# Last tile's fused scale and shift on VectorE in token layout, with the tail's logits and combine weights in another order

## The diff under test

For the last tile only, VectorE scales and shifts in token layout, half by half: `scale_y` computes (y - mean) * gf as soon as the statistics are there, and `shift_y` computes that times the inverse deviation, plus betaf, once GpSimd has delivered it. Both scale vectors are loaded for that a second time, broadcast to all 128 partitions, and read with a stride of six words. The transpose of a half waits for its half alone, and ScalarE applies one gelu without scale or shift to each half of 384 columns instead of one to each of six blocks. In the tail, the first part of `slot_logits` is split into its two chunks, of which the second follows the transposes of the last tile, and `row_logits` of the first four tiles moves behind the last projection. The combine weights of these tiles are shifted, exponentiated, divided and transposed later, and the numbers of unused products change.

```diff
+        self.gf_rows, self.betaf_rows = arena.take(P * self.FC), arena.take(P * self.FC)
...
+        self.smalls += [(tile, a[name].rearrange("p c -> (p c)").partition_broadcast(P))
+                        for name, tile in (('gf', self.gf_rows), ('betaf', self.betaf_rows))]
...
-        pe.wait_ge(self.s["y_norm"], t + 1)
+        pe.wait_ge(self.s["y_norm"], t + 1 + (n if t == TILES - 1 else 0))
...
     def fused_gelu(self, act, t, n):
         act.wait_ge(self.s["y_turned"], 2 * t + n + 1)
+        if t == TILES - 1:
+            self.nc.scalar.activation(self.y[:, n * self.HC:(n + 1) * self.HC], self.bank("fused", t, n)[:, 0:self.HC],
+                                      ACT.Gelu).then_inc(self.s["y_gelu"], 1)
+            return
...
+    def by_feature(self, words, half):
+        chunks = slice(half * self.FC // 2, (half + 1) * self.FC // 2)
+        return words.rearrange("q (p c) -> q c p", c=self.FC)[:, chunks, :]
+
+    def scale_y(self, dve, half):
+
+        cols = slice(half * self.HC, (half + 1) * self.HC)
+        y = self.y[:, cols].rearrange("q (c p) -> q c p", p=P)
+        dve.wait_ge(self.s["y_aggr"], TILES)
+        self.nc.vector.scalar_tensor_tensor(out=y, in0=y, scalar=self.yst[:, 0:1], in1=self.by_feature(self.gf_rows, half),
+                                            op0=ALU.subtract, op1=ALU.mult).then_inc(self.s["y_scaled"], 1)
+
+    def shift_y(self, dve, half):
+
+        cols = slice(half * self.HC, (half + 1) * self.HC)
+        y = self.y[:, cols].rearrange("q (c p) -> q c p", p=P)
+        dve.wait_ge(self.s["y_rstd"], TILES)
+        dve.wait_ge(self.s["y_scaled"], half + 1)
+        self.nc.vector.scalar_tensor_tensor(out=y, in0=y, scalar=self.yst[:, 1:2], in1=self.by_feature(self.betaf_rows, half),
+                                            op0=ALU.mult, op1=ALU.add).then_inc(self.s["y_norm"], 1)
...
         if (t := self.tile_at(k, self.NORM_Y)) is not None:
-            self.normalize_y(dve, t)
+            if t == TILES - 1:
+                for half in range(2):
+                    self.scale_y(dve, half)
+                for half in range(2):
+                    self.shift_y(dve, half)
+            else:
+                self.normalize_y(dve, t)
...
-    def slot_logits(self, pe, part):
+    def slot_logits(self, pe, part, chunk):
         first, stop = self.PARTS[part]
         sl, cols = self.ex['sl'], slice(first * P, stop * P)
         pe.wait_ge(self.s["xt_ready"], (stop + 1) // 2)
-        for k, rows in self.CHUNKS:
-            last = self.nc.tensor.matmul(self.lt[:, cols], sl[rows, k, :], self.xt[rows, k, cols], start=k == 0, stop=k == 1)
-        last.then_inc(self.s["lt"], 1)
+        k, rows = self.CHUNKS[chunk]
+        last = self.nc.tensor.matmul(self.lt[:, cols], sl[rows, k, :], self.xt[rows, k, cols], start=k == 0, stop=k == 1,
+                                     skip_group_check=True)
+        if k:
+            last.then_inc(self.s["lt"], 1)
 
...
-FIXED_WORDS, KV_WEIGHT_WORDS, WQ_WORDS, ATTEND_WORDS, LARGE_WORDS = 10784, 3072, 6144, 2766, 26120
+FIXED_WORDS, KV_WEIGHT_WORDS, WQ_WORDS, ATTEND_WORDS, LARGE_WORDS = 10784, 3072, 6144, 4302, 22664
...
                     if k == FUSED:
                         experts.turn(pe, 0)
-                        experts.slot_logits(pe, 0)
+                        experts.slot_logits(pe, 0, 0)
                     if k == LAST_Y:
-                        experts.row_logits(pe, 0)
-                keep_warm(SPARE_FUSED, 10)
+                        experts.slot_logits(pe, 0, 1)
+                experts.row_logits(pe, 0)
+                keep_warm(SPARE_FUSED, 1)
                 experts.turn(pe, 1)
-                experts.slot_logits(pe, 1)
+                keep_warm(SPARE_FUSED, 2)
+                experts.slot_logits(pe, 1, 0)
+                experts.slot_logits(pe, 1, 1)
                 experts.row_logits(pe, 1)
+                keep_warm(SPARE_CONTENTS, 3)
+                experts.turn_dispatch(pe)
                 experts.turn_combine(pe, 0)
-                keep_warm(SPARE_CONTENTS, 4)
-                experts.turn_dispatch(pe)
                 keep_warm(SPARE_LOGITS, 1)
                 experts.gather(pe)
                 experts.turn_combine(pe, 1)
@@ -1685,8 +1724,8 @@
                     if k == FUSED:
                         experts.store_turned(act, 0)
                         experts.store_turned(act, 1)
+                experts.store_turned(act, 2)
                 experts.exp_combine(act, 0)
-                experts.store_turned(act, 2)
                 experts.exp_dispatch(act)
                 experts.exp_combine(act, 1)
                 experts.warm_gelu(act)
@@ -1753,8 +1792,6 @@
                 kv.store_low(dve, 1)
                 for k in range(slot_at(kv.STEPS), att.SLOTS.stop):
                     if k == att.SLOTS.stop - 1:
-                        experts.shift_combine(dve, 0)
-                    if k == LAST_Y:
                         experts.first_maximum(dve)
                     att.vector_slot(dve, k)
                     if k == att.NO:
@@ -1769,10 +1806,11 @@
                         experts.normalize(dve, 0)
                     if k == FUSED:
                         experts.normalize(dve, 1)
-                experts.divide_combine(dve, 0)
                 experts.normalize(dve, 2)
+                experts.shift_combine(dve, 0)
                 experts.maximum(dve)
                 experts.shift_combine(dve, 1)
+                experts.divide_combine(dve, 0)
                 experts.dispatch(dve)
                 experts.divide_combine(dve, 1)
                 experts.rest_of_contents(dve)
```

More of the change, by code:

```diff
@@ L706, in __init__ @@
                  "q_turned phi_done phi_lo_done attended den_done rec_done o_done "
-                 "o_hi_done o_lo_done half_fused fused y_moved y_bn y_aggr y_var y_rstd y_norm "
+                 "o_hi_done o_lo_done half_fused fused y_moved y_bn y_aggr y_var y_rstd y_norm y_scaled "
                  "y_turned y_gelu y_lo_done out_proj h_biased h_done").split()
```

## The computation

```python
fused = jax.nn.gelu(_ln(out @ Wf + bf, gf, betaf), approximate=False)   # _ln(...)*gf + betaf over 768 features
h = h + fused @ Wo + bo

x = layernorm(h);  Xn = l2_normalize(x, axis=-1)
logits = einsum('bmd,dnp->bmnp', Xn, l2_normalize(slot_params, axis=1) * scale)
D = softmax(logits, axis=1)                       # dispatch: over the 640 tokens
C = softmax(logits.reshape(b, m, 32), axis=2)     # combine: over the 32 slots
X_tilde = einsum('bmd,bmnp->bnpd', Xn, D)
H = gelu(X_tilde @ W_down + b_down)               # one expert for each 4 slots
Y = einsum('bnpd,bmnp->bmd', H @ W_up + b_up, C)
h = h + Y
```

## The kernel as it stood

| | us |
|---|---|
| time, median of 3 runs (range) | 357.33 (357.03 to 357.83) |
| the profiled execution: its own time / span of its slowest core | 356.09 / 354.4 |
| spans of the eight cores | 351.0 to 354.4 |
| TensorE busy / VectorE / ScalarE / GpSimd, of the span | 92% / 76% / 76% / 50% |
| chain that ended last: TensorE / VectorE / ScalarE | 68% / 16% / 4% |

### One profiled run, no edit

The page is one execution under the profiler, slowest core; times in us unless marked ns, Lnnn a source line. Parts: engine busy times, 40 slices in busy tenths (PEclk is TensorE's granted clock), DMA queues, the critical chain, the costliest instruction groups (busy, mean ns, idle before and its releaser), DMA issues.

```text
span 354.4 us, 7543 instructions; the slowest of 8 cores (351.0 to 354.4 us)
## 1 busy us (share of the span) xinstructions
PE 326.7 (92%) x2769; PEld 230.1 (65%) x2769; DVE 268.5 (76%) x551; ACT 268.5 (76%) x454; POOL 178.2 (50%) x185
## 2 busy tenths in 40 slices
PE   0899979869997999999999999999999999999996
PEld 0866656648875876666666766676666766664764
DVE  2799999987686886898886879687886879463532
ACT  4999899966738898888889788988899787901440
POOL 4000400025999897886675667466575666330000
PEclk9999999999999999999999999999999999999985
DMA  7999998639300022122321222112141222220001
GB/s 177 310 336 360 291 268 266 192 93 276 126 2 0 4 46 46 26 43 46 46 47 24 44 47 46 37 32 46 37 55 24 44 47 45 46 46 0 0 2 56
DMA packets 41012, 32.61 MB, mean 92 GB/s; under 512 B 34128, under 2 KB 35344, under 8 KB 40720
## 3 DMA queue, kind: packets, MB, share of 16 engines
q1 hardware_dynamic: 40976, 32.14, 34.5%
HBM read 23.77 MB, written 0.49 MB: 68 GB/s over the span
## 4 chain that ended last, share of the span: by engine, by line
PE 68%; DVE 16%; issue 8%; ACT 4%; DMA 1%; POOL 1%; POOLq 0%; SPq 0%; DVEq 0%; ACTq 0%
PE banks L845 33%; DVE large L217 6%; PE banks L808 3%; PE banks L519 3%; DVE large L197 3%; PE banks L420 3%; PE banks L248 3%; PE banks L825 2%; PE banks L826 2%; PE banks L827 2%; PE banks L794 2%; PE banks L795 2%; PE banks L797 2%; PE banks L798 2%; PE banks L796 2%
## 5 line engine op out<-in xcount | busy, mean ns | idle before, releaser
L845 PE MATMUL banks<-large,sources 128*128 128x384 bf16 x720 | 128.6, 331 | 0.8 <-DVE sources L1034 0.8
L930 ACT ACTIVATE sources<-banks,fixed 64x384 f32<-64x384 f32 x160 | 106.7, 667 | 19.9 <-PE banks L808 17.7
L845 PEld LDWEIGHTS banks<-large,sources 128*128 128x128 bf16 x720 | 66.6, 95 | 49.2 <-issue 0.9
L1110 POOL TENSOR_TENSOR sources<-sources 128x384 bf16<-128x384 f32 x80 | 70.1, 879 | 49.6 <-ACT sources L930 49.2
L1103 POOL TENSOR_TENSOR heads<-heads,fixed 128x6 f32<-128x6 f32 x40 | 55.0, 1376 | 10.8 <-DVE heads L995 10.7
L248 PE MATMUL banks<-large 128*128 128x384 bf16 (+1 forms) x228 | 42.5, 341 | 16.5 <-ACT large L179 16.0
L248 PEld LDWEIGHTS banks<-large 128*128 128x128 bf16 (+1 forms) x228 | 25.8, 119 | 29.9 <-issue 16.2
L995 DVE TENSOR_REDUCE heads<-heads 128x6 f32<-128x390 f32 x40 | 22.3, 557 | 27.6 <-ACT heads L917 27.6
L317 POOL TENSOR_TENSOR fixed<-fixed 128x2 f32<-128x2 f32 (+1 forms) x3 | 2.7, 911 | 68.3 <-DVE fixed L332 68.3
L656 POOL TENSOR_TENSOR large<-large 128x768 bf16<-128x768 f32 (+1 forms) x23 | 33.2, 1469 | 3.6 <-DVE fixed L341 3.6
L217 DVE TENSOR_TENSOR large<-large 128x1536 bf16<-128x1536 f32 x17 | 29.7, 1746 | 0.0
(11 more groups left out here) (173 smaller groups left out, 644.2 us busy)
## 6 DMA issues: line engine op xcount, KB each, us to landing
large<-in_wf SPq DMA_DIRECT2D x24, 384.0 KB, 7.3
large<-in_tok_w SPq DMA_DIRECT2D x9, 576.0 KB, 13.4
sources<-in_wq_t SPq DMA_DIRECT2D x1, 3072.0 KB, 26.1
large<-in_x SPq DMA_DIRECT2D x6, 384.0 KB, 12.5
kv_weights<-in_kv_w SPq DMA_DIRECT2D x1, 1536.0 KB, 22.7
sources<-sources SPq DMA_TRANSPOSE x40, 2.8
large<-in_wo SPq DMA_DIRECT2D x1, 576.0 KB, 11.9
fixed<-in_bf SPq DMA_DIRECT2D x1, 384.0 KB, 16.9
```

The lines of the kernel that those rows point to most:

```text
L845: last = self.nc.tensor.matmul(self.ps_y[:, half, 0:self.HC], lhs, rhs[:, c, half * self.HC:(half + 1) * self.HC], start=c == 0 and n == 0 ...
L930: last = self.nc.scalar.activation(self.phi[sign * DH:(sign + 1) * DH, k % 2, :, head, :], self.turned_at(k)[rows, 0:self.PAIRS * P].rearr ...
L1110: self.nc.gpsimd.tensor_tensor(self.phi_lo[:, k % 2, :, head], self.phi[:, k % 2, :, head], self.phi_hi[:, k % 2, :, head], ALU.subtract). ...
```

## Measured

Change in run time: +1.9%.

| | before | after |
|---|---|---|
| time, median (range), us | 357.33 (356.75 to 358.04) | 364.1 (363.04 to 364.53) |
| the profiled execution's own time / span of its slowest core, us | 356.09 / 354.4 | 364.11 / 362.4 |
| spans of the eight cores, us | 351.0 to 354.4 | 355.9 to 362.4 |
| mean granted clock of the eight cores | 0.984 to 1.000 | 0.955 to 0.980 |

The change made the kernel slower: the ratio is 1.0192, with a 95% interval of 1.0172 to 1.0212. Medians are over all executions; ratios and intervals leave out the few in which one die ran slower at a lower clock. In the profiled executions the mean granted clock of every core is lower after the change than that of any core before. In the other four executions of the changed kernel three of 32 cores kept a mean clock of 0.997, and their spans were 350.2 to 350.6 us.

What follows compares the result with a forecast made beforehand. The end was taken to be set by a serial chain from the last row's normalization to the experts' softmaxes. Chain terms summed to -1.0 us, and the clock gain was 0.4 us: 355.9 us, range 354.0 to 357.5.

Steps and rivals of the forecast that it cites:

- a gain of 0.4 us: Clock in the tail: filling idle time before the late half clock, less about 1.2 us new idle time, saves 0.4 us.
- The late half clock: Core 2 at half clock from 345 to 350 us; core 4, at full clock, is spared over 3 us.
- The strongest way to the other side: Clock falls at new idle time near 328 us; projection and row logits at half speed: 359.0 us; slower overall 0.13.
- The sum at full clock: The serial chain from normalizing the last row to the experts' softmaxes gets shorter: -1.0 us in all.
- the projection was to start 1.1 us earlier: Last projection starts at 330.75 us, behind the second chunk of the slot logits: 1.1 us earlier.
- 0.1 was forecast: Products behind the dispatch exponential lose one group of fillers from the path, worth about 0.1 us.
- the wait for the last tile's statistics: Row logits (2.66 us) fit behind the projection while VectorE and GpSimd spend some 2.8 us on statistics and norm.
- the exp table load: Load of 1.28 us, hidden before, now behind the last copy; costs the dispatch exponential about 0.2 us.
- the added loads: Two more loads land while TensorE works on the tokenizer; nothing counted for them.
- The four VectorE instructions: Two scales and two shifts of 0.69 us each from 326.4 us; halves ready at about 328.5 and 329.25 us.

## Looking back

### Why the prediction was wrong

**The main cause.** The kernel became 1.9% slower (364.1 us against 357.33, ratio 1.0192) because TensorE's clock fell to half early in the tail and mostly stayed there: 30 us at half clock up to the last product on one core, where before no core had more than 8.4. From the last tile's statistics to the last products that core took 30.73 us; with the idle time filled, a core at full clock took 20.04. Two things in the change did it together. The second chunk of the slot logits moved behind the transposes, which, with the longer VectorE work, left TensorE idle for 1.42 us near 328 us, and in the profiled execution the clock fell behind it on all eight cores. And of ten unused 128-column products behind the projection one was left, now behind the 32-column row logits; on seven cores the clock came back for 3.4 us and fell again within 1.4 us of the end of the row logits, on six of them for good. With five unused products in the idle time the ratio to the kernel before fell from 1.0192 to 1.0073, and with the nine products back as well to 0.9986 (0.9971 to 1.0001): the loss is accounted for.

**The step that failed: the clock.** The prediction counted the clock as a gain of 0.4 us, since the change fills idle time ahead of the half clock that some cores had from 343 us on. In effect it took a filled TensorE as one that keeps its clock. With the new order of the tail alone, and scale and shift left on ScalarE, TensorE was busy 4.97 of 5.00 us with the projection and the row logits, and seven cores fell at 333.8 to 336.4 us and did not return. The trace of the kernel before had this already: three cores fell within 1.1 us of the end of the row logits, with no idle time in the five microseconds ahead. There the projection and ten unused products followed, and the clock was back 3.4 us later. The late half clock was also valued too high: of the 3.4 us between the spans of the two cores that the prediction compared, 0.64 us was there before the last tile's statistics (326.16 against 325.52 us).

**The risk was named and priced too low.** The strongest way to the other side was a fall at the new idle time, with projection and row logits (4.4 us) at half speed and the late fall as before: 359.0 us. Its own terms give more: 357.33 less 1.0 and 4.4 more are 360.7. The fall came as described, but the price let the clock come back behind that work until the late fall. On seven cores it did come back, around the end of the projection, but it fell again at 337 to 341 us, behind the row logits, at a time at which every core of the kernel before had the full clock. With the row logits put back ahead of the projection, the ten products behind it, and the idle time left, all eight cores came back between 338 and 344 us, only one fell again while TensorE worked, and the kernel took 360.11 us.

**The sum at full clock came out near, in part by luck.** Forecast were -1.0 us. From the aggregated statistics to the last products, on cores at full clock, the kernel before took 20.87 us and the changed kernel with its idle time filled 20.04 us: -0.83 us. But the projection was to start 1.1 us earlier and started 0.5 us earlier (5.14 us behind the statistics instead of 5.65). The work behind it made that up: fewer unused products and the later combine transposes put the transposes of the dispatch weights 0.91 us behind the start of their exponential instead of 1.46, 0.55 us gained where 0.1 was forecast. The row logits did fit into the wait for the last tile's statistics (they ended at 335.56 us there, and the rows were ready at 335.89), the exp table load cost about the 0.2 us foreseen, and the added loads cost about 0.1 us at most.

**A term of that sum was mis-sized.** The four VectorE instructions were forecast at 0.69 us, from an instruction of the same size in the page; they took 0.88 to 0.93 us. The first half was ready, and its transposes began, at 329.09 us, not at about 328.5; the second half at 329.9, not at 329.25. And the sum did not ask what the order gains without the VectorE part: 1.93 us at full clock (18.94 us against 20.87), so that this part costs 1.1 us of it. The scale and shift on VectorE alone, with the tail as before, made the kernel 0.5% slower (358.79 us against 356.86, ratio 1.0052).

### What to carry to other kernels

Before fillers or independent products are moved on TensorE, look at the granted clock by core in the stretches before and after, and at what kind of product stands in each stretch: a stretch that shows TensorE as fully busy can still be followed by a fall, as here within 1.6 us behind sixteen products of 32 columns. Work moved out of a wait of TensorE leaves idle time there, and that can cost more than its length: here 1.42 us of it, filled with unused products, was worth 1.2% of the time. Fill it before the new order is judged. Time the parts of a change apart at full clock and at the granted one, since here the new order alone shortened the tail by 1.9 us at full clock and came out as a slowdown of 0.5%.

### What the runs showed of the hardware

- The granted clock fell while TensorE was busy throughout: on a core of the run with the idle time filled it was 1.00 from 330 to 335 us with TensorE busy 5.00 of 5.00 us, and 0.58 in the next five, with 5.00 again. The Trainium skill, page "TensorE: Matmul & The Clock Gate", section "HAM oscillation — how this bites in real kernels", tells of waits of TensorE, longer than any here, behind which the clock falls. The first fall of the changed kernel came behind a wait too, but one of 1.42 us, and the second came without a wait; there the measurement decides.
- Within a run the cores differ: in that same execution four cores kept the full clock to 348 us and four lost it for good, at spans of 350.8 to 352.2 and 356.9 to 357.5 us. The time is that of the worst core, so a change that makes a fall likelier shows at once.
- The VectorE instructions that read one operand with a step of six words took 0.89 to 0.91 us in the mean, those of the same size without it 0.72. The Trainium skill, page "SBUF — State Buffer", section "Door 1: The DMA port swizzle (why `[64,N]` ≈ `[32,N]`)", says that fp32 reads at steps beyond four words pay a penalty. The trace agrees, but no run here changed the step alone.
- GpSimd's power of one word a partition took 1.05 us while these instructions ran, and 0.56 us before, when VectorE waited for it. It cost nothing here, as VectorE was still scaling when it ended.
